# A memset on GpSimd and the dummy matrix products around a gate sum change places in a vision-tower kernel

**Profile.** One profiled execution on the slowest core, in us unless ns is written; L12 is line 12 of the kernel. 1 busy time (PEld: TensorE's weight loads), 2 busy tenths in 40 slices (PEclk: granted clock), 3 DMA queues, 4 the chain that ended last, 5 costly groups with the idle time before them and its releaser, 6 DMA issues.

```text
span 149.8 us, 2610 instructions; the slowest of 8 cores (147.5 to 149.8 us)
## 1 busy us (share of the span) xinstructions
PE 113.9 (76%) x882; PEld 81.3 (54%) x882; DVE 114.1 (76%) x298; ACT 66.3 (44%) x142; POOL 50.9 (34%) x67
## 2 busy tenths in 40 slices
PE   0000101999897698979999898998989899999991
PEld 0000101767685376656776576555656666667880
DVE  1389789858799699799676779958997751486793
ACT  3002050001632302275878758647565797722360
POOL 2337928982980605022603600000233071112000
PEclk9999999999999959999999999999999999999999
DMA  4989300600174788684375465106000000000007
GB/s 120 237 256 344 134 2 0 125 15 0 34 220 105 207 195 233 191 217 121 94 180 156 139 178 154 61 19 193 2 4 2 0 9 0 0 0 0 7 11 269
DMA packets 13394, 15.86 MB, mean 106 GB/s; under 512 B 2116, under 2 KB 10436, under 8 KB 13252
## 3 DMA queue, kind: packets, MB, share of 16 engines
q1 hardware_dynamic: 13284, 15.67, 37.3%
q10 hardware_dynamic: 96, 0.02, 0.1%
HBM read 10.34 MB, written 4.19 MB: 97 GB/s over the span
## 4 chain that ended last, share of the span: by engine, by line
PE 53%; DVE 18%; DMA 7%; POOL 7%; issue 5%; ACT 4%; SPq 3%; DVEq 0%; ACTq 0%; POOLq 0%
PE ps_o L1063 9%; PE ps_s L1048 7%; PE ps_m L1031 7%; DVE prob L674 5%; DVE negm L826 4%; PE ps_b L1003 4%; PE ps_a L996 4%; PE ps_m L1165 4%; DMA img<-x 4%; SPq L378 3%; PE ps_a L989 3%; PE ps_b L996 2%; DMA parts_scratch<-parts 2%; DMA ks<-parts_scratch 2%; ACT parts L521 2%
## 5 line engine op out<-in xcount | busy, mean ns | idle before, releaser
L826 DVE TENSOR_REDUCE negm<-ps_m 128x2 f32<-128x512 f32 x64 | 41.3, 682 | 11.1 <-PE ps_m L1031 10.9
L592 ACT ACTIVATE prob<-ps_s 128x512 f32<-128x512 f32 x56 | 32.2, 599 | 16.6 <-PE ps_s L1048 16.1
L1031 PE MATMUL ps_m<-ks,qs 96*128 96x256 bf16 x128 | 24.8, 279 | 2.0 <-DMA ks<-parts_scratch 1.9
L1048 PE MATMUL ps_s<-qs,ks 98*128 98x256 bf16 x112 | 21.3, 274 | 0.6 <-ACT prob L592 0.4
L1087 PE MATMUL ps_s<-w_attn,ident 128*128 128x256 f32 x42 | 13.3, 471 | 8.4 <-DVE img L322 8.4
L1063 PE MATMUL ps_o<-prob,vaug 128*32 128x256 f32 x256 | 17.1, 385 | 0.1
L464 POOL TENSOR_TENSOR parts<-res,parts 128x512 bf16<-128x512 f32 x7 | 8.4, 1200 | 22.0 <-ACT parts L521 22.0
L1031 PEld LDWEIGHTS ps_m<-ks,qs 96*128 96x128 bf16 x128 | 12.1, 99 | 5.8 <-DMA ks<-parts_scratch 2.6
L1087 PEld LDWEIGHTS ps_s<-w_attn,ident 128*128 128x128 f32 x42 | 9.6, 238 | 10.1 <-issue 8.5
L1048 PEld LDWEIGHTS ps_s<-qs,ks 98*128 98x128 bf16 x112 | 9.4, 98 | 8.2 <-ACT prob L592 4.7
L484 POOL TENSOR_SCALAR rs<-mv 128x2 f32<-128x2 f32 x4 | 0.8, 192 | 38.5 <-DVE mv L863 38.5
(11 more groups left out here) (153 smaller groups left out, 220.9 us busy)
## 6 DMA issues: line engine op xcount, KB each, us to landing
parts_scratch<-parts SPq DMA_DIRECT2D x8, 256.0 KB, 2.8
qs<-parts_scratch SPq DMA_DIRECT2D x16, 128.0 KB, 2.6
ks<-parts_scratch SPq DMA_DIRECT2D x16, 128.0 KB, 2.6
gw<-gate_w SPq DMA_DIRECT2D x1, 1152.0 KB, 10.0
img<-x SPq DMA_DIRECT2D x2, 512.0 KB, 8.3
h<-img SPq DMA_DIRECT2D x8, 128.0 KB, 2.8
parts_scratch<-parts SPq DMA_DIRECT2D x8, 128.0 KB, 2.4
ks<-parts_scratch SPq DMA_DIRECT2D x16, 64.0 KB, 2.6
```

The lines of the kernel that those rows point to most:

```text
L592: act.activation(flat(prob[:, h % 8]), score_bank(i, h)[:], ACT.Exp, scale=SCALE).then_inc(exp_ok, 1)
L826: dve.tensor_reduce(negm[:, i % 2, half, c, 2 * j:2 * j + 2], scores, AX.X, ALU.max, negate=True).then_inc(max_ok, 1)
L1031: last = pe.matmul(ps_m[g % 3][:, j * T:(j + 1) * T], qs[i % 2][0:KS, 2 * pair + j, c * P:(c + 1) * P], ks[i % 2][0:KS, 2 * pair + j], sta ...
L1048: last = pe.matmul(score_bank(i, h)[:, c * T:(c + 1) * T], ks[i % 2][0:KM, h, c * P:(c + 1) * P], qs[i % 2][0:KM, h], start=True, stop=True)
```

**Timings so far.**

- time, median of 3: 152.38 us (151.85 to 153.23)
- the profiled execution: its own time: 151.6 us
- its span on the slowest core (core 1): 149.8 us
- spans of the 8 cores: 147.5 to 149.8 us
- busy on that core: TensorE products, VectorE: 113.9 us, 114.1 us (76% each)
- ScalarE, GpSimd: 66.3 us (44%), 50.9 us (34%)

**Task.**

```python
def tok(x, ...):                        # three Haar levels
    for _ in range(3):
        cur, h, v, d = dwt2(cur); details.append((h, v, d))
    rec = cur * sigmoid(cur.reshape(B, -1) @ Wa + ba)[:, :, None]
    for (h, v, d), (Wd, bd) in zip(reversed(details), det_params):
        w = softmax(stack([h, v, d], axis=1).reshape(B, -1) @ Wd + bd)
        rec = idwt2(rec, h * w[:, 0], v * w[:, 1], d * w[:, 2])
    return rec

def attn(x, Wk, Wq, Wo, bo):            # 16 heads of 16; the values are the keys
    k, q, v = x @ Wk, x @ Wq, x @ Wk    # split into heads
    return softmax(q @ k.T / 4) @ v @ Wo + bo

def ffn(x, weight, ln_gamma, ln_beta):  # norm, ternary weight, inputs clipped by their largest size
    ...

h = tok(x)
h = h + attn(layernorm(h))
h = h + ffn(layernorm(h))
```

**Change tried.** GpSimd's memset of the ones in `vaug` moves from behind the second pair's transform to the top of its program, ahead of the wait for the first image. The dummy products ahead of the second pair's gate sum become nine instead of seven, those behind it two instead of five.

```diff
-WARM = 7
+WARM = 9
 LAST_FF = (5, )
...
-WARM_TO_IMAGE = 5
+WARM_TO_IMAGE = 2
 WARM_TO_KEYS = 5
...
             pool.wait_ge(made_pool, 2)
             pool.tensor_copy(identb[:], ident[:]).then_inc(made_pool, 1)
+            pool.memset(vaug[:, :, :, :, D:2 * D], 1.0).then_inc(ones_ok, 1)
 
             pool.wait_ge(x_in[0], 16)
             forward(pool, seq, 0, 0, POOL_PAIRS).then_inc(fwd0_pool, 1)
...
             seq.link(forward(pool, seq, 1, 1))
             forward(pool, seq, 1, 2).then_inc(fwd_done, 1)
-            pool.memset(vaug[:, :, :, :, D:2 * D], 1.0).then_inc(ones_ok, 1)
```

**Outcome.** About level: a run takes 0.46% less time than it did.

| | before | after |
|---|---|---|
| median of 20 executions each | 152.22 us (150.92 to 153.25) | 151.22 us (150.65 to 152.71) |
| ratio after to before | | 0.9954, 95% interval 0.9934 to 0.9974 |
| spans of the 8 cores, profiled execution | 147.5 to 149.8 us | 147.4 to 149.5 us |

The ratios in this document leave out executions in a slower state, in which the cores of a die run at a lower granted clock. So the ratio is a better figure than the two medians: 0.46%, or 0.70 us of 152.22, between 0.40 and 1.00 us. The change makes the kernel a little faster.

What follows compares the result with a forecast made beforehand. Bound: one chain from the input to the first attention scores. Saving 1.36 us behind the gate sum less up to 0.9 us ahead nets 0.5 to 1.3; 0.8 us reaches the end: 151.6 us, range 150.6 to 152.5.

Steps and rivals of the forecast that it cites:

- step for the DRAM trip: From the transposes through projection, split and DRAM trip: most of the shift should reach the end, 0.8 us on the slowest core.
- The memset is free at the top of GpSimd's program: Start of GpSimd's program: the memset falls into its 4.23 us of waiting for the image and costs nothing there.
- The tokens are ready about 1.4 us sooner: VectorE's normalised tokens: ready at about 32.7 instead of 34.1 us; then only TensorE's queue holds the transposes.
- Three products fewer give 1.36 us: TensorE's queue between gate sum and transposes: 6 of 10 instructions saved, 0.6 x 2.26 = 1.36 us.
- The two products added in front cost 0.9 us: TensorE's queue ahead of the gate sum: 4 instructions, 0.9 us without slack; net gain 0.5 to 0.7, with slack up to 1.3.
- The way to a slower kernel: Dummy products around the gate sum, all at slow pace (1.8 us per two): transposes some 1.3 us later, 153.7 us.

**Why the prediction was right, and where its step for the DRAM trip fell short.**

The prediction was 151.6 us, 0.8 us below the 152.38 known then, within 150.6 to 152.5; measured were 151.22 us, and 0.70 us less by the ratio (0.9954). The main cause is the one that it named: three dummy products fewer stand between the gate sum and the first image's transposes, and the memset no longer stands ahead of `rstd`, so that the tokens are there when TensorE is. The transposes start 1.23 us sooner on the mean of the eight cores (7.66 us after the first dummy product instead of 8.89), and 0.47 us of that are left at the first exponential of the softmax. That the forecast 0.8 us came so near to 0.70 is partly luck: it was put together from a smaller gain (0.5 to 0.7 us on a core like the profiled one, up to 1.3 on others) and little loss behind it, while seven of eight cores gained 1.26 to 1.30 us and about half of that was lost.

- **The memset is free at the top of GpSimd's program.** Right: it ran from 1.79 to 3.59 us, and the image landed 1.41 us later.
- **The tokens are ready about 1.4 us sooner, and alone that is worth nothing while five dummy products stand in TensorE's queue.** The first half was predicted and measured (VectorE's 1.46 us of waiting went away, and the tokens were ready 1.54 us sooner). The second was tested by moving the memset alone: transposes still at 8.88 us, ratio 1.0013 (0.9981 to 1.0044).
- **Three products fewer give 1.36 us.** Right, with the memset out of the way: with seven products in front and the rest of the change in place, the transposes followed the start of the gate sum after 1.19 us instead of 2.49, 1.30 us less. Alone they give little. With the dummy products changed and the memset left in place TensorE waited 0.82 us for the tokens, the transposes came 0.29 us sooner, and the ratio was 0.9996 (0.9967 to 1.0025).
- **The two products added in front cost 0.9 us where the queue has no slack, nothing where it has.** The division was right: on the core whose dummy products were slowest the gate sum started 0.56 us later and the gain was 0.84 us (predicted 0.5 to 0.7), on the seven others it was 1.26 to 1.30 us (predicted up to 1.3). A gate sum that came the whole 0.9 us later was seen on no core. The two earned nothing that the runs resolve either: with seven products in front and the rest of the change in place the kernel took 150.98 us, ratio 0.9939 (0.9910 to 0.9967), with the transposes 7.59 us after the first dummy product on all cores.
- **The shift is carried by projection, split and DRAM trip to the end.** This is the step that fell short. It held for the first image: first store 1.23 us sooner, first products on its stacked operands 1.37 us sooner. But the prediction followed one image through DRAM and left out what stands behind it in the same queue: the second pair's tokens are issued by SyncE after the first image's loads, and the change brought their issue forward by 0.48 us only, because the last loads waited for a store: they followed its issue by 3.25 us on the mean and 4.03 at most, against 2.44 and 2.54 us before. VectorE's wait for these tokens rose from 0 to 0.77 us to 0.58 to 1.65 us. With these transfers on ScalarE's queue the changed kernel reached the statistics behind that wait 0.87 us sooner, 1.52 us ahead of the kernel before instead of 0.65, so up to there it was SyncE's queue that took the gain. In time the move showed no gain: the ratio was 0.9937 with it and 0.9954 without (intervals overlap).
- **The way to a slower kernel** was that the added products and those behind the gate sum run at the slow pace of 0.45 us for an instruction. Those behind the gate sum took 1.11 us for four instructions on every core of the profiled execution, and the added ones lengthened the slowest row of dummy products from 6.31 us (14 instructions) to 7.13 us (18), by 0.82 us and not 1.8.

The Trainium skill says in "DMA: Bandwidth & Descriptors", section "Issuing engines are not separate DMA queues", that transfers started by different engines run on the same 16 DMA engines and interleave, and that a second issuer saves only issue time. The runs agree in part: in the changed kernel the tokens were issued 2.67 us sooner on ScalarE's queue (22.67 us after the first dummy product instead of 25.34), and the stacked loads beside them came later (TensorE waited up to 2.04 us for them instead of 0.88 us). But what was saved was more than issue time, since the first queue had also been standing at a wait for a store.

What stays open: why the store lands later in the changed kernel. The queue's slow issue lies ahead of that store before the change and mostly behind it after, which might let the queue empty before it in one case and not in the other. The runs speak against this as the whole reason: with the dummy products changed alone the slow issue also lay behind the store, on all eight cores, and yet the loads followed after 2.41 to 3.11 us (mean 2.63); with the memset moved alone it lay ahead of it, and they followed after 2.37 to 3.12 us (mean 2.65). All readings of places within the kernel are from one execution each; with seven products in front the token transfers came 0.95 us sooner instead of 0.48, so the loss varies in size.

**What to carry to other kernels.**

Filler ahead of a critical instruction and a late operand of that instruction hide each other: here each alone moved the time by less than the measurement resolves (ratios 1.0013 and 0.9996), both together by 0.46%. A gain on one image of a pipeline is followed not only along that image's own chain but through every queue that it shares with the next one: after the change look at the waits for transfers that were level before (here 0.77 us at most, then up to 1.65). Before moving such a transfer to another queue, look at what it will run beside.

**What the runs showed of the hardware.**

TensorE's granted clock fell to 0.50, the lower of its two levels (1.2 and 2.4 GHz), in the middle of the kernel on single cores, in a stretch of sparse products with waits between them. In the changed kernel with the tokens on ScalarE's queue it fell behind waits of 1.83 to 2.04 us (cores 2, 3 and 4) and stayed at 1.00 behind waits of 1.24 us and less. The length of one wait does not decide it: on core 1 of the kernel before the clock fell behind a wait of 1.23 us, on core 0 of the changed kernel at the end of a wait of 0.77 us that followed one of 1.24 us, and on core 7 of the kernel before with the tokens moved it stayed at 1.00 behind a wait of 1.75 us. Over 20 executions of the changed kernel the cores with a mean granted clock of 0.99 or less had a mean span of 149.3 us, the others 148.1 us, and in 9 of the 20 the slowest core was one of them: about as much as the change brings at the transposes.

The granted clock does not show every change of TensorE's pace. On core 1 of the kernel before, the seven dummy products that follow 8.39 us of idleness took 6.31 us, 0.45 us for an instruction, and the five behind the gate sum 2.40 us, 0.24 us for one; the granted clock reads 1.00 through both.
